# A feed-forward network in pairs of chunks: one gate bank, one up bank, operations of 512 columns

### Which function is being tuned?

```python
xn = _layernorm(x)
x = x + _L0_attn_ref(xn, wq, wk, wv, wo) + _L0_ffn_ref(xn, ...)

# attention: 16 heads of 8 columns, rotary position, softmax(q k / sqrt(8)) v, then wo
# network: 16 experts of 64 hidden columns, the best 2 of a softmax, and a shared one of 256
gates = jax.nn.softmax(xt @ Wg.T, axis=-1)
scores, inds = jax.lax.top_k(gates, TOP_K)
scores = scores / jnp.sum(scores, axis=-1, keepdims=True)
g = jnp.einsum('td,ehd->teh', xt, We_gate)
u = jnp.einsum('td,ehd->teh', xt, We_up)
h = jax.nn.silu(g) * u
y_all = jnp.einsum('teh,edh->ted', h, We_down)
y_sel = jnp.take_along_axis(y_all, inds[:, :, None], axis=1)
y = jnp.sum(y_sel * scores[:, :, None], axis=1)
shared = jax.nn.silu(xt @ Ws_gate.T) * (xt @ Ws_up.T) @ Ws_down.T
y = y + jax.nn.sigmoid(xt @ Wsg.T) * shared
```

### Which lines change?

Two chunks are taken at a time. The gate halves of a pair fill one bank (512 columns), the up halves the other; gate and up are two steps of TensorE, each with its own place. tanh, `act`, `hidden_u` and the multiplication by the routing gates run once for each pair, on 512 columns. Each bank has no second: a gate step waits for the `act` of the pair before, an up step for its `hidden_u`. `hidden_u` has 5 buffers of 512 columns in place of 12 of 256. There are 8 groups of warm products in place of 9, and all lists have new places.

```diff
-NCH = B * CHUNKS
-WARMS = 9
+DUO = 2
+DUOS = CHUNKS // DUO
+NCH = B * DUOS
+WARMS = 8
...
-        PB, HU = 8, 12
+        PB, HU = 8, 5
...
-        gu_bank = [bank(f"gu_bank{i}") for i in range(2)]
+        gate_bank, up_bank = bank("gate_bank"), bank("up_bank")
...
-                    if n > 1:
-                        pe.wait_ge(hidden_u_done, n - 1)
-                    for g in range(2):
-                        last = project(gu_bank[n % 2][:, g * S:(g + 1) * S], [w[:, ch, g, :] for w in wgu],
+                    if name == "gate":
+                        if n > 0:
+                            pe.wait_ge(act_done, n)
+                        dst, g, filled = gate_bank, 0, gate_filled
+                    else:
+                        if n > 0:
+                            pe.wait_ge(hidden_u_done, n)
+                        dst, g, filled = up_bank, 1, up_filled
+                    for c_ in range(DUO):
+                        last = project(dst[:, c_ * S:(c_ + 1) * S], [w[:, DUO * duo + c_, g, :] for w in wgu],
                                        [part[:, b, :] for part in xnT])
-                    last.then_inc(gu_filled, 1)
+                    last.then_inc(filled, 1)
...
-                    act_fn(tanh[:, n % 2, :], gu_bank[n % 2][:, 0:S], ACT.Tanh, scale=0.5).then_inc(tanh_done, 1)
+                    act_fn(tanh[:, n % 2, :], gate_bank[:, :], ACT.Tanh, scale=0.5).then_inc(tanh_done, 1)
...
                     v.scalar_tensor_tensor(out=act[:, n % 2, :], in0=tanh[:, n % 2, :], scalar=1.0,
-                                           in1=gu_bank[n % 2][:, 0:S], op0=ALU.add, op1=ALU.mult)\
+                                           in1=gate_bank[:, :], op0=ALU.add, op1=ALU.mult)\
...
-                    v.tensor_tensor(hidden_u[:, n % HU, :], act[:, n % 2, :], gu_bank[n % 2][:, S:2 * S],
+                    v.tensor_tensor(hidden_u[:, n % HU, :], act[:, n % 2, :], up_bank[:, :],
                                     ALU.mult).then_inc(hidden_u_done, 1)
...
-                    g.tensor_tensor(hidden[:, ch, :], hidden_u[:, n % HU, :], gates_b[b % DEPTH][:, min(ch, PAIRS), :],
-                                    ALU.mult).then_inc(hidden_done, 1)
+                    if duo < PAIRS // DUO:
+                        by = gates_b[b % DEPTH][:, DUO * duo:DUO * (duo + 1), :]
+                    else:
+                        by = gates_b[b % DEPTH][:, PAIRS:PAIRS + 1, :].to_broadcast([P, DUO, S])
+                    g.tensor_tensor(hidden[:, duo, :].rearrange("p (c s) -> p c s", c=DUO),
+                                    hidden_u[:, n % HU, :].rearrange("p (c s) -> p c s", c=DUO), by, ALU.mult)\
+                        .then_inc(hidden_done, 1)
```

A few of the new places in TensorE's list of 256 steps (277 before):

```diff
-    "up": (10, 11, 14, 16, 20, 21, 25, 26, 28, 29, 34, 44, 48, 61, 69, 75, 82, 99, 103, 107, 118, 122, 131,
-          135, 146, 166, 172, 182, 187, 203, 207, 214, 218, 232, 243, 246, 255, 261, 266, 268),
...
+    "gate": (10, 14, 20, 25, 29, 36, 48, 63, 73, 84, 100, 124, 133, 150, 160, 185, 199, 208, 228, 239),
+    "up": (11, 16, 24, 28, 34, 45, 55, 68, 82, 109, 130, 141, 154, 177, 187, 195, 202, 214, 242, 247),
+    "down": (31, 39, 41, 51, 58, 95, 119, 126, 170, 182, 196, 205, 212, 218, 226, 237, 244, 250, 253, 255),
```

More of the change, by code:

```diff
@@ L121 @@
              "max": (B, HALVES), "pv": (B, VALUE_RUNS), "out": (B,), "outT": (B,), "wo": (B,), "main": (B,
-             MAIN_RUNS), "scan": (B, MAIN_RUNS), "warm": (WARMS,), "up": (NCH,), "down": (NCH,)}
+             MAIN_RUNS), "scan": (B, MAIN_RUNS), "warm": (WARMS,), "gate": (NCH,), "up": (NCH,), "down": (NCH,)}
 PE_PLACES = {
[L124 to L141, removed]
-    "up": (10, 11, 14, 16, 20, 21, 25, 26, 28, 29, 34, 44, 48, 61, 69, 75, 82, 99, 103, 107, 118, 122, 131,
-          135, 146, 166, 172, 182, 187, 203, 207, 214, 218, 232, 243, 246, 255, 261, 266, 268),
@@ L144 @@
-    "down": (35, 37, 38, 42, 51, 57, 59, 67, 77, 85, 102, 105, 116, 128, 138, 156, 157, 164, 170, 177, 196, 198,
-            209, 213, 219, 222, 228, 235, 237, 238, 249, 253, 258, 265, 269, 270, 272, 273, 275, 276),
+    "xnT": (4, 12, 30, 54),
+    "rope": (7, 8, 18, 19, 50, 59, 92, 99),
+    "vg": (5, 15, 43, 66),
+    "gates": (47, 85, 183),
+    "gates_b": (22, 21, 26, 23, 27),
+    "max": (49, 76, 94, 117, 144, 162, 194, 220),
+    "pv": (78, 88, 105, 114, 138, 146, 156, 165, 173, 191, 215, 222, 231, 234, 245, 246),
@@ new lines @@
+    "out": (143, 181, 230, 249),
+    "outT": (163, 204, 248, 252),
+    "wo": (184, 224, 251, 254),
+    "main": (60, 62, 65, 70, 71, 75, 77, 80, 90, 91, 93, 96, 97, 101, 102, 107, 111, 112, 116, 118, 122, 123,
+            129, 132, 134, 137, 142, 145, 148, 151, 152, 158, 159, 164, 166, 168, 172, 175, 178, 180, 186, 189,
+            192, 193, 197, 201, 206, 207, 210, 216, 219, 221, 223, 225, 227, 229, 232, 233, 235, 236, 238, 240,
+            241, 243),
+    "scan": (32, 33, 35, 37, 38, 40, 42, 44, 46, 52, 53, 56, 57, 61, 64, 67, 69, 72, 74, 79, 81, 83, 86, 87, 89,
+            98, 103, 104, 106, 108, 110, 113, 115, 120, 121, 125, 127, 128, 131, 135, 136, 139, 140, 147, 149,
+            153, 155, 157, 161, 167, 169, 171, 174, 176, 179, 188, 190, 198, 200, 203, 209, 211, 213, 217),
@@ L146 @@
+    "warm": (0, 1, 2, 3, 6, 9, 13, 17),
+    "gate": (10, 14, 20, 25, 29, 36, 48, 63, 73, 84, 100, 124, 133, 150, 160, 185, 199, 208, 228, 239),
+    "up": (11, 16, 24, 28, 34, 45, 55, 68, 82, 109, 130, 141, 154, 177, 187, 195, 202, 214, 242, 247),
+    "down": (31, 39, 41, 51, 58, 95, 119, 126, 170, 182, 196, 205, 212, 218, 226, 237, 244, 250, 253, 255),
 }
@@ L151 @@
 ACT_PLACES = {
[L152 to L171, removed]
+    "xnT": (4, 13, 34, 42),
+    "vg": (5, 18, 36, 49),
+    "gates": (37, 61, 116),
+    "gates_b": (23, 21, 28, 26, 30),
+    "main": (45, 46, 48, 51, 52, 56, 58, 59, 62, 63, 64, 68, 69, 70, 71, 74, 75, 76, 78, 80, 82, 83, 85, 86, 90,
+            91, 92, 95, 98, 100, 101, 102, 103, 105, 108, 109, 112, 113, 114, 115, 117, 119, 120, 123, 125, 128,
+            130, 131, 133, 134, 135, 137, 139, 141, 142, 144, 145, 146, 147, 148, 149, 151, 152, 153),
+    "outT": (104, 129, 156, 157),
+    "tanh": (11, 17, 22, 27, 31, 35, 44, 47, 54, 60, 72, 84, 88, 99, 110, 118, 127, 132, 143, 154),
+    "round": (6, 8, 14, 20, 16),
+    "pad": (0, 2),
+    "moment": (1, 7, 19, 33),
+    "xn": (3, 9, 25, 40),
+    "parts": (12, 15, 29, 32, 50, 53, 73, 77),
+    "gap_exp": (10, 24, 39, 97),
+    "send_gates": (43, 89, 121),
+    "max": (38, 55, 65, 79, 93, 106, 122, 136),
+    "send_shift": (41, 57, 67, 81, 94, 111, 126, 138),
+    "heads_t": (66, 87, 96, 107, 124, 140, 150, 155),
 }
@@ L176 @@
 DVE_PLACES = {
[L177 to L193, removed]
+    "rope": (6, 9, 21, 25, 55, 64, 87, 90),
+    "max": (54, 76, 88, 100, 116, 130, 148, 158),
+    "out": (114, 140, 164, 168),
+    "wo": (141, 163, 169, 170),
+    "scan": (38, 39, 40, 42, 43, 44, 46, 48, 50, 57, 58, 60, 61, 66, 68, 69, 71, 72, 74, 78, 79, 80, 82, 83, 85,
+            89, 92, 93, 94, 95, 96, 98, 99, 102, 103, 104, 106, 107, 108, 110, 111, 112, 113, 117, 119, 120,
+            122, 125, 126, 131, 132, 133, 135, 136, 139, 143, 146, 149, 151, 152, 154, 155, 156, 157),
+    "split": (5,),
+    "act": (12, 18, 28, 32, 37, 45, 62, 70, 77, 86, 97, 105, 115, 121, 134, 144, 150, 159, 162, 165),
+    "hidden_u": (14, 26, 29, 36, 41, 52, 65, 73, 91, 101, 109, 118, 123, 137, 142, 147, 153, 160, 166, 167),
+    "norm": (0, 1, 3, 4, 15, 17, 31, 35),
+    "gating": (2, 7, 8, 11, 19, 20, 22, 23, 24, 27, 30, 33, 34, 47, 49, 51, 53, 56, 59, 63, 67, 81, 84, 124, 127,
+              128, 129, 138),
+    "parts": (10, 13, 16),
+    "partial": (75, 145, 161, 171),
 }
@@ L197 @@
 POOL_PLACES = {
[L198 to L204, removed]
+    "gated": (13, 14, 16, 18, 19, 26, 28, 31, 33, 34, 35, 36, 37, 38, 39, 40, 41, 42, 43, 44),
+    "split": (6, 8, 11, 9),
+    "pad": (0, 3, 25, 1),
+    "rstd": (2, 5, 10, 21),
+    "xnT_low": (4, 7, 20, 27),
+    "parts": (12, 15, 17, 22, 23, 24, 29, 30, 32),
 }
@@ L208 @@
 SP_PLACES = {
-    "store_parts": (0, 2, 7, 11),
+    "store_parts": (0, 2, 6, 10),
     "load_rows": (1, 3, 8, 12),
     "load_gates": (5, 14, 18),
-    "store_out": (15, 20, 21, 22),
-    "send_shift": (4, 6, 9, 10, 13, 16, 17, 19),
+    "store_out": (16, 20, 21, 22),
+    "send_shift": (4, 7, 9, 11, 13, 15, 17, 19),
 }
@@ L323, in build @@
         out_t = sb("out_t", [P, S])
[L326 to L329, removed]
+        tanh = sb("tanh", [P, 2, DUO * S])
+        act = sb("act", [P, 2, DUO * S])
+        hidden_u = sb("hidden_u", [P, HU, DUO * S])
+        hidden = c("wgu").rearrange("p (n s) -> p n s", n=DUOS)
         partial = sb("partial", [P, 2, T, D])
@@ L371, in build @@
         pv_done, heads_t_done, den_done = sem("pv_done"), sem("heads_t_done"), sem("den_done")
-        gu_filled, tanh_done, act_done = sem("gu_filled"), sem("tanh_done"), sem("act_done")
```

(65 more changed lines are left out.)

### What did one profiled run look like?

The page is one execution under the profiler, slowest core; times in us unless marked ns, Lnnn a source line. Parts: engine busy times, 40 slices in busy tenths (PEclk is TensorE's granted clock), DMA queues, the critical chain, the costliest instruction groups (busy, mean ns, idle before and its releaser), DMA issues.

```text
span 130.0 us, 3394 instructions; the slowest of 8 cores (128.4 to 130.0 us)
## 1 busy us (share of the span) xinstructions
PE 124.4 (96%) x1182; PEld 102.3 (79%) x1182; DVE 97.5 (75%) x277; ACT 78.6 (61%) x196; POOL 57.3 (44%) x73
## 2 busy tenths in 40 slices
PE   6999699998999999999999999999999999999991
PEld 4789599997878996697969667978769877978791
DVE  6249999668999999988799898598967184450671
ACT  7954867485434587464576764658465657677420
POOL 6643724779996335922855000000992014340440
DMA  3899622814170690425002370086101940010101
GB/s 63 137 278 305 217 77 67 202 28 120 64 166 21 145 216 10 125 61 165 26 8 72 85 192 28 3 230 137 42 11 45 230 96 0 3 40 8 40 1 40
DMA packets 7233, 12.34 MB, mean 95 GB/s; under 512 B 1147, under 2 KB 5425, under 8 KB 6449
## 3 DMA queue, kind: packets, MB, share of 16 engines
q1 hardware_dynamic: 6880, 12.05, 36.4%
q10 hardware_dynamic: 337, 0.09, 0.3%
HBM read 9.91 MB, written 2.15 MB: 93 GB/s over the span
## 4 chain that ended last, share of the span: by engine, by line
PE 83%; DVE 6%; DMA 5%; SPq 2%; issue 1%; ACT 0%; ACTq 0%
PE gu_bank L439 21%; PE y_bank L599 14%; PE pv_bank L543 12%; PE a_bank L508 12%; PE v_bank L518 11%; DMA xin<-x 5%; PE v_bank L439 4%; PE a_bank L497 3%; PE a_bank L477 1%; PE v_bank L572 1%; PE v_bank L555 1%; PE v_bank L527 1%; DVE act L868 1%; DVE gap L778 1%; PE a_bank L563 1%
## 5 line engine op out<-in xcount | busy, mean ns | idle before, releaser
L713 ACT ACTIVATE probs<-a_bank 128x512 f32<-128x512 f32 x64 | 37.3, 596 | 20.0 <-PE a_bank L508 18.7
L965 POOL TENSOR_TENSOR const<-hidden_u,gates_b 128x256 f32<-128x256 f32 x40 | 28.5, 734 | 41.8 <-DMA gates_b<-gates_dram 28.0
L854 DVE TENSOR_REDUCE neg_max<-v_bank 128x2 f32<-128x512 f32 x64 | 42.5, 685 | 4.0 <-PE v_bank L518 3.3
L439 PE MATMUL gu_bank<-xnT_high,weights_high 128*128 128x256 f32 x80 | 25.5, 318 | 1.2 <-DVE hidden_u L876 1.2
L868 DVE SCALAR_TENSOR_TENSOR act<-tanh,gu_bank 128x256 f32<-128x256 f32 x40 | 16.3, 412 | 13.6 <-ACT tanh L734 13.6
L518 PE MATMUL v_bank<-rows 123*128 123x256 bf16 x128 | 23.9, 274 | 0.4 <-DVE neg_max L854 0.4
L599 PE MATMUL y_bank<-const 128*128 128x128 f32 x160 | 23.6, 276 | 0.0
L508 PE MATMUL a_bank<-rows 125*128 125x256 bf16 x128 | 23.6, 274 | 0.0
L439 PE MATMUL gu_bank<-xnT_low,weights_high 128*128 128x256 f32 x80 | 22.5, 282 | 0.0
L439 PE MATMUL gu_bank<-xnT_high,weights_low 128*128 128x256 f32 x80 | 22.4, 281 | 0.0
L734 ACT ACTIVATE tanh<-gu_bank 128x256 f32<-128x256 f32 x40 | 15.1, 380 | 10.9 <-PE gu_bank L439 9.0
(11 more groups left out here) (88 smaller groups left out, 156.3 us busy)
## 6 DMA issues: line engine op xcount, KB each, us to landing
gates_b<-gates_dram SPq DMA_DIRECT2D x6, 576.0 KB, 7.5
const<-consts SPq DMA_DIRECT2D x6, 256.0 KB, 7.3
parts_dram<-parts SPq DMA_DIRECT2D x4, 384.0 KB, 2.8
rows<-parts_dram SPq DMA_DIRECT2D x8, 192.0 KB
rows<-parts_dram SPq DMA_DIRECT2D x4, 256.0 KB
const<-consts SPq DMA_DIRECT2D x1, 704.0 KB, 8.8
rows<-parts_dram SPq DMA_DIRECT2D x4, 128.0 KB
out<-result SPq DMA_DIRECT2D x4, 128.0 KB, 1.7
```

Of the source, the lines that this page charges most:

```text
L439: last = mm(dst, w[i], x_parts[j], start=(n == 0), stop=(n == len(PASSES) - 1))
L713: act_fn(probs[:, s % PB, :, :], src[:, :].rearrange("p (t s) -> p t s", t=T), ACT.Exp, scale=SCALE).then_inc(a_free, 1)
L854: v.tensor_reduce(neg_max[:, half, at, :], src[:, :].rearrange("p (t k) -> p t k", t=T), AX_X, ALU.max, negate=True).then_inc(v_free, 1)
L965: g.tensor_tensor(hidden[:, ch, :], hidden_u[:, n % HU, :], gates_b[b % DEPTH][:, min(ch, PAIRS), :], ALU.mult).then_inc(hidden_done, 1)
```

### What were the times without the change?

| | |
|---|---|
| time, median of 3 runs | 131.79 us (131.67 to 131.94) |
| the profiled execution's own time | 131.74 us |
| its span, slowest core | 130.0 us (cores 128.4 to 130.0) |
| granted TensorE clock | 1.000 (one core 0.999) |
| TensorE products, busy | 124.4 us, 96% |
| TensorE weight loads, busy | 102.3 us, 79% |
| VectorE busy | 97.5 us, 75% |
| ScalarE busy | 78.6 us, 61% |
| GpSimd busy | 57.3 us, 44% |

### What was expected?

The prediction took TensorE to bound the kernel, though not evenly. From 131.8 us it took 0.9 for warm products and 1.4 for VectorE, and gave back 0.9 for single banks: 130.4 us, range 128.4 to 132.5.

### Faster or slower?

The edit cost 2.0% of the run time.

The kernel after takes 134.16 us (133.96 to 134.35) against 131.73 us for the kernel before, measured beside it: 1.0196 times as long, with a 95% interval of 1.0174 to 1.0217. It is 2.4 us slower, outside the range of 128.4 to 132.5 us that was given.

A forecast was written before the change was run, and what follows sets the result against it.

The forecast's parts named there:

- TensorE bounds the kernel, and the bubbles lie in the first 50 us: Whole kernel: TensorE bounds it unevenly, with small bubbles of perhaps 2 to 3 us in all in the first 50 us.
- VectorE saves 5.6 us, a quarter of which returns, and GpSimd saves little, off the path: VectorE's 80 operations (33.0 us) become 40 (27.4 us); about 1.4 us returns where VectorE is full; GpSimd saves little.
- GpSimd's term: GpSimd's multiplication by the routing gates: 0.734 us for 256 columns should near 1.4 us for 512, saving little.
- Eight warm products fewer and single banks cancel at 0.9 us each: Eight warm TensorE products removed save about 0.9 us; gate steps waiting on single banks, mainly in the first 20 us, cost 0.9.
- the sum: Whole kernel: 131.8 - 0.9 (warm products) - 1.4 (VectorE) + 0.9 (single banks) = 130.4 us.
- The way to the other side: Single gate and up banks stall TensorE behind queued reductions, 0.2 us at each of 20 pairs: 132.5 us; chance of slower 0.25.

### Why was the prediction wrong?

**The main cause.** The kernel became 2.4 us slower because GpSimd's multiplication by the routing gates became one operation of 512 columns (1.28 us) in place of two of 256 (0.73 us each). Small VectorE operations of the routing that start beside a GpSimd operation take until it ends. In a chain of them at 25 to 31 us, four operations that take 0.16 to 0.23 us when they are not held took 1.10 to 1.26 us each, two beside the wide product and two beside GpSimd operations of unchanged width that the delay had brought them beside. VectorE came late with `hidden_u`, the operation that frees the up bank, and TensorE stood still for 1.8 us. With only that multiplication put back into halves, all else as changed, the kernel took 130.58 us, 1.0% less than the kernel before; with halves for the first four pairs alone it took 130.82 us.

**TensorE bounds the kernel, and the bubbles lie in the first 50 us.** Right. TensorE is busy for 94% of the span after the change (96% before), and most of what was lost or won shows at 30 to 40 us: 78 products before, 54 on the slowest core after, 87 with the halves.

**VectorE saves 5.6 us, a quarter of which returns, and GpSimd saves little, off the path.** This is the step that failed. The durations came as computed, `act` and `hidden_u` falling from 32.7 to 27.1 us. GpSimd's term was sized right as well (1.4 us estimated, 1.28 us measured), but it was counted only as GpSimd's own time. That a longer GpSimd operation makes VectorE longer was left out: the forecast put this cost at nothing. The six routing operations that are held most took 1.48 us together per batch before and 2.63 us after (means of four batches), 4.6 us more in all, and VectorE's busy time rose by 3.1 us instead of falling by 5.6 (by 2.3 us as a mean of the eight cores). The 5.6 us was also too large by itself. Consecutive VectorE operations overlap in the trace: as means of the cores, their durations add up to 16.1 us more than the busy time before and 13.4 us more after, so with 40 operations fewer 2.7 us of overlap went as well. Even with GpSimd's product back in halves VectorE was busy for 96.1 us, 1.8 less than before.

The sign was in the profile before. `gates`, four elements wide, took 0.71 us beside GpSimd operations of about 0.7 us (the first line shows three of them merged; core 0):

```profile
29.46 2.09 POOL L965 TENSOR_TENSOR const<-hidden_u,gates_b 128x256 f32<-128x256 f32 x3
...
29.51 0.71 DVE L801 TENSOR_SCALAR gates<-gap_rec 128x4 f32<-128x4 f32 x1
```

The Trainium skill states how the two engines hold each other in SBUF — State Buffer, section "Who interferes with whom": a VectorE instruction in a mode that uses two ports, or with two inputs in SBUF beside a GpSimd instruction that reads SBUF, contends with GpSimd, and whichever issues second is blocked until the first has ended. By that rule `hidden_u`, with one input in PSUM, should not be held; the trace agrees: with GpSimd's product in halves, one that began 0.28 us into a GpSimd operation of 1.24 us took 0.65 us.

**Eight warm products fewer and single banks cancel at 0.9 us each.** Neither term was measured by itself. What was measured is the whole change without the wide GpSimd operation: 1.4 us less than the kernel before, as the sum had said. That agreement is at least in part luck. In that run TensorE waits once for the gate bank, 0.9 to 1.3 us by core, at about 16 us, and never for the up bank; the kernel before waits up to 1.2 us there for its two banks. As means of the cores that is 1.0 against 0.7 us: beyond what two banks cost, these waits show 0.3 us for single banks, not 0.9. What the eight warm products were worth stays open.

**The way to the other side: 0.2 us at each of 20 pairs behind queued reductions.** The side was right, by luck: the mechanism was not. There was one long wait of 1.8 us in place of twenty short ones, and what VectorE's queue held was not reductions but routing operations waiting for GpSimd. The single up bank carried the delay to TensorE, but it was not needed for that: with the late `hidden_u` moved ahead of the routing operations the up bank's wait vanished, and TensorE waited 1.6 us for a row maximum, at 132.84 us.

**What the prediction had no term for: the clock.** In the runs after the change, three to six of eight cores fell from 2.4 to 1.2 GHz behind the 1.8 us of idle time. On the slowest core the windows of 1 us from 33 to 38 us give 0.14, then three times 0.50, then 0.07 us of work not done, 1.7 us in all. With the idle time filled by sixteen products of zeros, every core kept a mean clock of 0.999 or more and the time was 133.48 us, 1.5 us over the kernel before where it had been 2.4. So about 0.9 us of the loss is the clock and 1.5 us the late VectorE; the intervals (0.65% to 1.68% against 1.74% to 2.17% over before) do not meet, though only just, and the share is known only to some 0.7 us.

The Trainium skill says in TensorE: Matmul & The Clock Gate, Part 1, that the clock gate passes either all or half of the clock, depending on how busy TensorE has been; the granted clock of 1.00 and 0.50 in windows of 1 us agrees. Why cores with the same wait of 1.8 us differ, some falling and some not, stays open; behind the wait of 1.6 us for a row maximum, with `hidden_u` moved ahead, no core fell in ten runs (0.998 or more).

### What carries over to other kernels?

Before making a GpSimd operation wider, look at what VectorE does beside it: a VectorE operation of 0.16 us that lasts as long as its GpSimd neighbour is the sign, and the price is up to the neighbour's whole length, paid again if the next small operation starts beside the next GpSimd one. Two short GpSimd operations can be better than one long one even where they cost GpSimd more, as here 57.7 us against 54.4 for a kernel 2.7% faster. An idle time of TensorE costs more than itself when the clock falls behind it (0.9 us of 2.4 here), so look at the granted clock of every core, not only at the wait.

### What did the runs show of the hardware?

- Held VectorE operations end with the GpSimd operation beside them, within 0.1 us, whatever their own size: 2, 4 and 64 elements for each partition took 1.10, 1.25 and 1.20 us beside operations of 1.16, 1.28 and 1.15 us.
- A boundary between two GpSimd operations is enough for VectorE to get in: between two halves of 0.7 us, `gap_one` took 0.16 us on all eight cores, and the operation behind it waited for one half (0.81 us on core 0).
- GpSimd is lengthened in turn: `rope_c` took 1.24 to 1.26 us on six cores where `picked_w` began within 0.02 us of it and took 0.23 us, and 1.16 us on the core where `picked_w` had ended before and on the one where `picked_w` took 1.23 us.
- After 1.8 us without products the granted clock of the slowest core was 0.50 from about 33.7 to 37.1 us, beginning 1.7 us after products had started again; with products of zeros in the idle time the mean clock stayed at 0.999 or more on every core.
